# Two transformer blocks on one core: the feed forward's first product in contractions of 128 and 32 channels, value and gate paired, and a reordered opening

### Which function is being tuned?

```python
h1 = _ln(x, n1_g, n1_b)
x = _attn(h1, h1, q1, k1, v1, o1_w, o1_b, heads) + x
h2 = _ln(x, n2_g, n2_b)
x = _attn(h2, context, q2, k2, v2, o2_w, o2_b, heads) + x
h3 = _ln(x, n3_g, n3_b)
proj = h3 @ ff_w1 + ff_b1                       # 160 -> 1280
a, g = jnp.split(proj, 2, axis=-1)              # value, gate
ff = a * jax.nn.gelu(g, approximate=False) @ ff_w2 + ff_b2
x = ff + x
# second block
hs = _mha(x @ Wq, enc @ Wk, enc @ Wv)           # enc: context[:, :508]
out = (hs + ca_hs2) @ Wout + b_out + x          # ca_hs2: from context[:, 508:] and x
```

### What does the change do?

The buffer of the feed forward's input (`hF`) holds channels 0 to 127 in one plane and channels 128 to 159 twice in another, in partitions 0 to 31 and 32 to 63. `lnT` of that norm makes two transposes and four 32-column products with the identity, in place of four transposes. An `ffg` step takes both `misc` banks, for gate and value: first the 128-row products, in column tiles of 32, then the 32-row products with 128 columns, value in row tile 0 and gate in row tile 32, alternating. The `ffa` steps of TensorE are gone; VectorE reads the value two slots after the step. The weights are loaded as 128 rows and twice 32 rows, with no clearing of their buffer; gain and shift of this norm come by six small loads. In the opening, offsets of clears, loads and projections are other ones, and the first two chunks' maxima are 0.8 slots apart. The diff, cut to its core:

```diff
@@ offsets of the steps, in slots
-    "norm": 3,
+    "norm": 2,
...
-    "ffg": 17,
+    "ffg": 16.8,
     "ffg_by": 2.4,
-    "ffa": 25.4,
-    "ffa_by": -0.99,
     "gelu": 24.3,
     "gate": 31,
     "ff2": 34.5,
     "ff2_by": 1,
     "xT": 40.3,
-    "qt": 44.5,
+    "qt": 45,
...
-    "vtext": 3,
+    "vtext": 2,
...
+    "self_0": -40.5,
+    "self_1": -33.2,
+    "qk0_0": 3.4,
+    "qk1_0": 5.4,
+    "v_0": 9.3,
+    "qk0_1": 3.2,
+    "qk1_1": 5.4,
+    "v_1": 9.3,
+    "rows_0": -28.4,
+    "rows_1": -13,
+    "rows_by_0": 0.3,
+    "kctx_0": 12,
+    "kctx_by_0": 8.6,
+    "camq_0": 2.1,
+    "cakv_0": 9,
...
+    "context_0": -32.8,
+    "context_1": 10,
...
+    "context_4": 72,
...
+    "weights_0": -40,
+    "weights_1": -7,
+    "vones_0": -38,
+    "vones_1": -29.8,
+    "kones_0": -61,
+    "kones_1": -42,
+    "kones_2": -16,
+    "mx_early": 0,
+    "mx_step": 0.8,
...
+    "clear_Wv": -35.8,
+    "clear_hT2": -30.7,
+    "clear_ctxT2": -30.6,
+    "clear_oT0": -25,
+    "clear_oT1": -24.9,
+    "ffa_read": 2,
 }
-CLEARED = ("hT0", "qk", "v1", "kctx", "cakv", "ctxT0", "hT1", "q2", "Wq", "o1", "o2", "Wout", "ff1", "ctxT1", "v2", "Wv", "hT2", "ctxT2", "oT0", "oT1")
-CLEARED_AT = dict(zip(CLEARED, (-60, -60, -60, -44, -43.9, -43.8, -43.7, -43.6, -43.5, -43.4, -43.3, -43.2, -34.9, -31, -30.9, -30.8, -30.7, -30.6, -25, -24.9)))
+CLEARED = sorted(("hT0", "qk", "v1", "kctx", "cakv", "ctxT0", "hT1", "q2", "Wq", "o1", "o2", "Wout", "ctxT1", "v2", "Wv", "hT2", "ctxT2", "oT0", "oT1"), key=lambda name: AT["clear_" + name])
...
@@ Plan
+            if c < 2:
+                ends[c], steps[c] = ends[c] - AT["mx_early"], AT["mx_step"]
...
             self.plain(end + AT["ffg"] + AT["ffg_by"] * o, "ffg", b, o)
-            self.pe.append((end + AT["ffa"] + AT["ffa_by"] * o, ("ffa", b, o)))
-            self.dve.append((end + AT["ffa"] + 0.95 + AT["ffa_by"] * o, ("ffa", b, o)))
+            self.pe.append((end + AT["ffg"] - 0.01 + AT["ffg_by"] * o, ("ffa", b, o)))
+            self.dve.append((end + AT["ffg"] + AT["ffa_read"] + AT["ffg_by"] * o, ("ffa", b, o)))
...
@@ two_blocks
+        hF = sb("hF", [128, 2, N])
+        gain_ff, shift_ff = sb("gain_ff", [128, 2]), sb("shift_ff", [128, 2])
...
-        hT_no = {s[1:]: i for i, s in enumerate(s for s in plan.act if s[0] == "lnT" or s[0:2] == ("hi", "xT"))}
+        hT_no = {s[1:]: i for i, s in enumerate(s for s in plan.act if s[0] == "lnT" and s[1] < 2 or s[0:2] == ("hi", "xT"))}
...
-        N_FIRST, N_CTX, N_LATE, N_REST = 1 + 2 + 3, 3 + 2, 4 + 2, 4 + 2 + 3 + 4
+        N_FIRST, N_CTX, N_LATE, N_REST = 1 + 2 + 3, 3 + 2, 2 + 2, 4 + 2 + 3 + 3 + 6 + 3
...
-            for k in range(1, 3):
-                vectors(k, w_in)
+            vectors(1, w_in)
...
-                        sp.wait_ge(cleared, CLEARED_NO["ff1"])
-                        sp.dma_start(w_ff1[0:HALF, :, :], w["ff_w1"].rearrange("(c p) n -> p c n", c=2)).then_inc(w_rest, 16)
+                        sp.dma_start(w_ff1[:, 0, :], w["ff_w1"][0:128, :]).then_inc(w_rest, 16)
+                        for i in range(2):
+                            sp.dma_start(w_ff1[32 * i:32 * i + 32, 1, :], w["ff_w1"][128:D, :]).then_inc(w_rest, 16)
                         sp.dma_start(w_ff2[:, :, :], w["ff_w2"].rearrange("(j p) n -> p j n", p=128)).then_inc(w_rest, 16)
                         sp.dma_start(pick[:, :], w["pick"]).then_inc(w_rest, 16)
-                        with nc.allow_non_contiguous_dma(reason="a vector of a few hundred values, once"):
+                        with nc.allow_non_contiguous_dma(reason="vectors of a few hundred values, once"):
+                            for to, src in ((gain_ff, "n3_g"), (shift_ff, "n3_b")):
+                                sp.dma_start(to[:, 0:1], w[src][0:128].rearrange("(p o) -> p o", o=1)).then_inc(w_rest, 16)
+                                for i in range(2):
+                                    sp.dma_start(to[32 * i:32 * i + 32, 1:2], w[src][128:D].rearrange("(p o) -> p o", o=1)).then_inc(w_rest, 16)
...
-                    turn(bank, xn[norm_no[args] % 2], TT, 128)
+                    src = xn[norm_no[args] % 2]
+                    if k < 2:
+                        turn(bank, src, TT, 128)
+                    else:
+                        for t in range(TT):
+                            nc.tensor.transpose(bank[:, t * 128:(t + 1) * 128], src[:, t, 0:128], ident[:, :])
+                            for i in range(2):
+                                last = nc.tensor.matmul(bank[32 * i:32 * i + 32, N + t * 128:N + (t + 1) * 128], src[:, t, 128:D], ident[:, :],
+                                                        start=True, stop=True)
+                        last.then_inc(misc_full, 1)
...
-                elif name in ("ffg", "ffa"):
+                elif name == "ffa":
+
+                    continue
+                elif name == "ffg":
                     b, o = args
-                    bank = bank_for(*step)
+                    pair = (bank_for("ffa", b, o), bank_for(*step))
                     pe.wait_ge(*emptied_at("lnT", 2, b))
-                    src = hT[hT_no[2, b] % 3]
-                    for i in range(min(2, FJ - 2 * o)):
-                        col = (FF if name == "ffg" else 0) + (2 * o + i) * 128
-                        for c in range(2):
-                            last = project(bank[:, i * 256:(i + 1) * 256], w_ff1[:, c, col:col + 128], src[:, c, :],
-                                           start=(c == 0), stop=(c == 1))
-                    last.then_inc(misc_full, 1)
+                    src = hF
+                    blocks = min(2, FJ - 2 * o)
+                    for i in range(blocks):
+                        for h in range(2):
+                            col = FF * h + (2 * o + i) * 128
+                            project(pair[h][:, i * 256:(i + 1) * 256], w_ff1[:, 0, col:col + 128], src[:, 0, :], start=(i == 0), stop=False)
+                    for i in range(blocks):
+                        for h in range(2):
+                            col = FF * h + (2 * o + i) * 128
+                            last = nc.tensor.matmul(pair[h][:, i * 256:(i + 1) * 256], w_ff1[32 * h:32 * h + 32, 1, col:col + 128],
+                                                    src[32 * h:32 * h + 32, 1, :], start=False, stop=(i == blocks - 1))
+                            if i == blocks - 1:
+                                last.then_inc(misc_full, 1)
...
+                    if k == 2:
+                        nc.scalar.activation(hF[:, 0, :], bank[:, 0:N], ACT.Identity, bias=shift_ff[:, 0:1], scale=gain_ff[:, 0:1])
+                        nc.scalar.activation(hF[0:64, 1, :], bank[0:64, N:2 * N], ACT.Identity, bias=shift_ff[0:64, 1:2], scale=gain_ff[0:64, 1:2])\
+                            .then_inc(emptied["A"], 1)
+                        continue
```

More of the change, by code:

```diff
@@ L132 @@
     "self": 54.8,
-    "context": 10,
     "kctx": 12.5,
@@ L177 @@
     "fin": 11.7,
-}
-CLEARED = ("hT0", "qk", "v1", "kctx", "cakv", "ctxT0", "hT1", "q2", "Wq", "o1", "o2", "Wout", "ff1", "ctxT1", "v2", "Wv", "hT2", "ctxT2", "oT0", "oT1")
-CLEARED_AT = dict(zip(CLEARED, (-60, -60, -60, -44, -43.9, -43.8, -43.7, -43.6, -43.5, -43.4, -43.3, -43.2, -34.9, -31, -30.9, -30.8, -30.7, -30.6, -25, -24.9)))
+    "self_0": -40.5,
[13 more added lines that the diff above has]
+    "cakv_0": 9,
+    "vctx_0": 22,
+    "context_0": -32.8,
+    "context_1": 10,
+    "context_2": 30,
+    "context_3": 50,
+    "context_4": 72,
+    "context_5": 90,
+    "context_6": 110,
+    "context_7": 130,
+    "ident_bf": -21,
+    "lay_ctx": -36,
+    "lay_late": -28.5,
+    "weights_0": -40,
[7 more added lines that the diff above has]
+    "mx_step": 0.8,
+    "clear_hT0": -60,
+    "clear_qk": -59.99,
+    "clear_v1": -59.98,
+    "clear_kctx": -44,
+    "clear_cakv": -43.9,
+    "clear_ctxT0": -44.8,
+    "clear_hT1": -43.7,
+    "clear_q2": -38.1,
+    "clear_Wq": -43.5,
+    "clear_o1": -43.4,
+    "clear_o2": -43.3,
+    "clear_Wout": -43.2,
+    "clear_ctxT1": -28,
+    "clear_v2": -31.9,
+    "clear_Wv": -35.8,
[4 more added lines that the diff above has]
+    "ffa_read": 2,
+}
+CLEARED = sorted(("hT0", "qk", "v1", "kctx", "cakv", "ctxT0", "hT1", "q2", "Wq", "o1", "o2", "Wout", "ctxT1", "v2", "Wv", "hT2", "ctxT2", "oT0", "oT1"), key=lambda name: AT["clear_" + name])
 CLEARED_NO = {name: i + 1 for i, name in enumerate(CLEARED)}
@@ L204, in __init__ @@
         for b in range(B):
-            self.before_self(b, 20 * b - AT["self"] if b > 1 else (-40, -30.2)[b])
-            self.context(b, 20 * b - AT["context"] if b else -33)
+            self.before_self(b, 20 * b - AT["self"] if b > 1 else AT[f"self_{b}"])
+            self.context(b, AT[f"context_{b}"])
             self.after_self(b, 20 * (b + 1))
@@ L209, in __init__ @@
             self.last_blocks(b, self.first_slot["cam", b])
-        self.dve.append((-21, ("ident_bf",)))
-        self.act.append((-34, ("lay", "ctx")))
```

(31 more changed lines are left out.)

### Where does the old version spend its time?

One profiled execution on the slowest core, in us unless ns is written; L12 is line 12 of the kernel. 1 busy time (PEld: TensorE's weight loads), 2 busy tenths in 40 slices (PEclk: granted clock), 3 DMA queues, 4 the chain that ended last, 5 costly groups with the idle time before them and its releaser, 6 DMA issues.

```text
span 863.3 us, 24125 instructions
## 1 busy us (share of the span) xinstructions
PE 770.4 (89%) x9848; PEld 393.1 (46%) x9848; DVE 586.4 (68%) x1225; ACT 525.8 (61%) x1068; POOL 261.7 (30%) x292
## 2 busy tenths in 40 slices
PE   4679899979988888999999999989899998999996
PEld 2234444434433433444444444445445565555554
DVE  7465767658777667676767676776537657777782
ACT  3225666656556657767666676766775655566654
POOL 5543556544344211112112212131414221111111
PEclk8667999999999879999999999999999999999999
DMA  5463333433334021111111112100224334444410
GB/s 126 114 165 92 103 109 94 125 96 83 109 103 124 23 73 19 34 40 49 47 48 43 53 36 60 36 25 18 73 69 117 91 94 120 121 125 128 132 33 16
DMA packets 65765, 68.37 MB, mean 79 GB/s; under 512 B 16084, under 2 KB 59736, under 8 KB 63928
## 3 DMA queue, kind: packets, MB, share of 16 engines
q1 hardware_dynamic: 65128, 66.53, 28.1%
q10 hardware_dynamic: 528, 0.31, 0.1%
HBM read 46.61 MB, written 19.78 MB: 77 GB/s over the span
## 4 chain that ended last, share of the span: by engine, by line
PE 68%; DVE 18%; ACT 6%; issue 5%; DMA 1%; POOL 1%; SPq 1%; POOLq 0%; DVEq 0%; ACTq 0%
PE misc L799 26%; PE o_bank L1031 14%; PE mx_bank L977 12%; PE st_bank L1006 9%; DVE neg_max L1267 9%; ACT probs L1188 3%; DVE rest L1243 2%; PE misc L805 1%; PE misc L1042 1%; PE misc L955 1%; PE misc L956 1%; ACT hT L1083 1%; DVE x_sb L1249 1%; PE misc L989 1%; DVE ctx_sb L1329 1%
## 5 line engine op out<-in xcount | busy, mean ns | idle before, releaser
L1267 DVE TENSOR_REDUCE neg_max<-mx_bank 128x1 f32<-128x512 f32 (+3 forms) x640 | 412.2, 682 | 177.6 <-PE mx_bank L977 176.5
L1188 ACT ACTIVATE probs<-st_bank 128x512 f32<-128x512 f32 (+1 forms) x672 | 357.1, 570 | 181.3 <-PE st_bank L1006 179.6
L977 PE MATMUL mx_bank<-k_rows,q_rows 48*128 48x256 bf16 (+2 forms) x768 | 183.8, 352 | 33.0 <-DVE neg_max L1267 24.7
L1031 PE MATMUL o_bank<-probs,v_rows 128*32 128x256 f32 (+2 forms) x2688 | 178.1, 381 | 1.1 <-ACT probs L1188 1.0
L1006 PE MATMUL st_bank<-q_rows,k_rows 50*128 50x256 bf16 (+1 forms) x1216 | 150.3, 278 | 10.6 <-ACT probs L1188 9.5
L977 PEld LDWEIGHTS mx_bank<-k_rows,q_rows 48*128 48x128 bf16 (+1 forms) x768 | 49.9, 96 | 128.7 <-DVE neg_max L1267 91.1
L1006 PEld LDWEIGHTS st_bank<-q_rows,k_rows 50*128 50x128 bf16 (+1 forms) x1216 | 58.4, 98 | 101.1 <-issue 51.0
L1031 PEld LDWEIGHTS o_bank<-probs,v_rows 128*32 128x32 f32 (+1 forms) x2688 | 75.3, 112 | 63.1 <-issue 30.8
L799 PE MATMUL misc<-hT,w_ff 128*32 128x256 f32 x1280 | 79.0, 387 | 3.2 <-ACT hT L1083 3.2
L1399 POOL TENSOR_TENSOR ff_buf<-ff_buf 128x1280 f32<-128x1280 f32 x8 | 23.2, 2900 | 122.3 <-DVE ff_buf L1258 122.3
L799 PEld LDWEIGHTS misc<-hT,w_ff 128*32 128x32 f32 x1280 | 40.2, 111 | 31.5 <-issue 5.3
(11 more groups left out here) (129 smaller groups left out, 917.6 us busy)
## 6 DMA issues: line engine op xcount, KB each, us to landing
ctx_scr<-ff_buf SPq DMA_DIRECT2D x16, 384.0 KB, 3.6
k_rows<-ctx_scr SPq DMA_DIRECT2D x16, 240.0 KB
k_rows<-ctx_scr SPq DMA_DIRECT2D x24, 160.0 KB
kc_rows<-xT_scr SPq DMA_DIRECT2D x48, 80.0 KB
k_rows<-ctx_scr SPq DMA_DIRECT2D x8, 480.0 KB
qk_parts<-cakv_scr SPq DMA_DIRECT2D x8, 480.0 KB, 4.2
qk_scr<-qk_parts SPq DMA_DIRECT2D x16, 192.0 KB, 3.1
k_rows<-ctx_scr SPq DMA_DIRECT2D x8, 320.0 KB
```

What stands on the lines that cost most here:

```text
L977: last = nc.tensor.matmul(mx_bank[no % MX_BANKS][0:n_q, r * f.nk:(r + 1) * f.nk], q_of(f, b)[row:row + f.rows, slot, q0:q0 + n_q], k_of(f, ...
L1031: last = nc.tensor.matmul(o_bank[HW * k:HW * (k + 1), half_of * f.nq:(half_of + 1) * f.nq], v_tile(f, b, kt, ks, GH * g + k), probs[0:ks, ...
L1188: nc.scalar.activation(probs[:, u % P_RING, k, 0:2 * f.nq], bank[:, 0:2 * f.nq], ACT.Exp, scale=f.scale).then_inc(exp_done, 1)
L1267: nc.vector.tensor_reduce(neg_max[c % 2][0:f.n_q, col:col + f.per_bank], mx_bank[no % MX_BANKS][0:f.n_q, 0:f.per_bank * f.nk].rearrange("p ...
```

### How fast was the old version?

| what | value |
|---|---|
| time, median of 3 runs | 865.51 us (855.28 to 866.45) |
| profiled execution: its time, its span | 865.1 us, 863.3 us |
| TensorE matmul busy | 770.4 us (89% of the span) |
| VectorE busy | 586.4 us (68%) |
| ScalarE busy | 525.8 us (61%) |
| GpSimd busy | 261.7 us (30%) |
| mean granted TensorE clock | 0.954 of full speed |
| chain that ended last | PE 68%, DVE 18%, ACT 6%, issue 5% |
| first exponential's scores (`st_bank`) | 62.59 us after the start |

### Faster or slower?

New time over old: 1.048, so slower.

The changed kernel takes 901.2 us (median of 4 runs, 899.6 to 902.8), the kernel before 860.4 us beside it: a ratio of 1.048, 95% interval 1.041 to 1.055. It is slower, where faster was predicted. The profiled execution of the changed kernel spans 901.0 us, that of the kernel before 863.3 us.

A forecast was written before the change was run, and what follows sets the result against it. TensorE was taken to set the pace where the feed forward runs, busy 261.8 of 280 us. From 865.5 us, - 18 (pairing) + 2 (transposes) - 3 (opening) + 2 (banks) gave about 848 us, range 838 to 860.

The forecast's parts named there:

- TensorE time taken out there should come off the end nearly whole: Cross attention with the feed forward: TensorE, busy 261.8 of 280 us, sets the pace, so its savings shorten the kernel.
- If the 32-row float32 products pair as well, 4.6 us become 2.3: Feed forward's first product, second contraction: two row tiles side by side halve 4.6 us an element, saving 18 us over eight.
- about +0.2 us an element: Transposes of the feed forward's input: two of four go, two pairs of 128-column products come; 2 us in all.
- At 2.4 slots between steps these just fit: Feed forward steps holding both misc banks: the next step's wait for ScalarE's and VectorE's reads just fits; 2 us charged.
- The forecast's slower case: 32-row products do not pair, TensorE stands about 0.5 us at each of 24 steps: about 876 us; slower given chance 0.04.
- 3 us net: Opening: weights' clear dropped, a fill moved behind the first split, 4 us less what eight more sync-queue loads take back.

### Why was the prediction wrong?

**The main cause.** The prediction was 848 us, the kernel took 901.2 us. The pairing of value and gate needs both products at the same time, so the value products, which had stood behind the gate's, came ahead of the GELU. There they had been TensorE's work while ScalarE, with two table loads of 1.28 us and the GELU of 1.27 us, made no exponentials. With that order alone, put into the kernel before with its old products, and VectorE's reads of the value moved with it, it took 911.2 us, 1.056 of the time before (1.0505 to 1.0623). With the value products put back behind the gate's, and the pairing given up for it, the changed kernel took 875.5 us instead of 901.2. In the profiled executions the eight turns of cross attention took 366.1 us before, 402.1 after the change, 411.5 with the order alone in the old kernel and 375.1 with the value products put back.

**What the hole consists of.** The hole is the time that TensorE idles around the GELU. One turn of cross attention, with the feed forward of the element before it, went from 46.32 to 50.94 us, +4.62. To part the clock from the rest, a run of the changed kernel had the GELU replaced by a copy of the same size, which needs no table load; the turn of it that is used here kept the full clock:

| part, us per turn | from | value |
|---|---|---|
| new form of the products and transposes, at full clock | TensorE busy 43.51 before, 42.60 changed with the copy | -0.91 |
| half clock behind the hole | busy 44.00 changed, 42.60 with the copy | +1.40 |
| more waits for exponentials | 0.8 to 2.6 | +1.8 |
| more waits for the row maxima and their split into bf16 parts (VectorE) | maxima 1.0 to 1.4, split 0.8 new | +1.2 |
| waits for VectorE to empty the banks | new | +0.9 |
| longer wait for the normalised input | 0.4 to 0.6 | +0.2 |

The sum is 4.6. Seven of the eight turns of cross attention have a feed forward in them and grew by 4.6 to 6.1 us each, the other one by nothing; the eight together grew by 36.0 us, which is nearly all of the 37.7 us between the spans.

**ScalarE's table loads are over half of it.** With that copy for the GELU, the changed kernel took 879.4 us, 22 us less, and its cross attentions 378.5 us instead of 402.1; the kernel before, with the same replacement, took 1.001 of its time (0.9965 to 1.0054). So the two loads, 2.57 us a turn, had been hidden whole, and were laid bare by the order. The Trainium skill's page "ScalarE: Activation LUTs", section "What ACT_TABLE_LOAD costs", puts the load at about 1283 ns, and a switch with a drain at 2.66 us. The trace agrees on the load, 1.28 us; no drain shows beside it, since the GELU starts 1.30 us after its load does, and there the measurement decides. The rest is the same order without the table loads: 16 us above the kernel before remain, 12.4 of them in the cross attentions. There TensorE waits for VectorE's maxima and their split, which the value products had covered too, and for VectorE to empty the banks. How much each of these weighs is read from the one turn above and not shown by a run of its own.

**"TensorE time taken out there should come off the end nearly whole".** This is the step that failed. It took the share of busy time in 280 us of cross attention, 261.8 us, for a promise about each stretch of it. TensorE was busy under the GELU because the value products stood there. The change made them shorter and moved them, and the prediction priced only the first; it has no term for what ScalarE does in that stretch. The time taken out was overrated as well: 0.91 us a turn, an estimated 7 us over eight elements, where 16 were forecast.

**"If the 32-row float32 products pair as well, 4.6 us become 2.3".** To pair means that the 32-row products of value and gate, in two row tiles, run side by side. The mechanism held: eight paired 32-row instructions took 1.06 us, and four unpaired ones, in the kernel with the value products put back, 1.06 us too. The size was off: for two blocks of 128 channels of value and of gate, the second contraction took about 1.86 us and its paired replacement 1.06, where the forecast has half, 0.93. The 32-row products of an element take 2.75 us instead of 2.3. From the timelines, an element's steps went from 9.2 to 7.5 us, 1.7 us less instead of 2.3. The Trainium skill's page "TensorE: Matmul & The Clock Gate", section "Why this matters for your kernels", has it that a single product 32 rows deep takes as long as one 128 deep, and that the gain is the concurrency of tiles; on the concurrency the trace agrees, in the 1.06 us for four and for eight.

**The new transposes, "about +0.2 us an element".** They cost +0.58: four transposes took 0.63 us, two with four 32-column products 1.21 us, up to the start of the next product.

**"At 2.4 slots between steps these just fit".** This was said of the two banks that each feed forward step takes, and of the reads by ScalarE and VectorE that the next step waits for; 2 us were charged. The waits cost TensorE 0.39 and 0.47 us an element, 0.9 in all, 7 us over eight elements. The forecast's slower case, 876 us, gave them 12 us, and had the 32-row products not pair at all. It was right to fear the banks, but they are the smaller price. The greater one is that the product which needs both results at once can't stand behind the GELU. The wait does not need the pair: with the order alone in the old kernel, where each step takes one bank, the same wait is 1.0 us.

**The opening, "3 us net".** Counted were 4 us of clears and fills taken from ahead of the first split in VectorE's queue, less what eight more loads take back; in the traces it is six more loads (six small ones for two, three of the weights for one). That split's residue, what the bf16 part leaves over, starts at 14.33 us instead of 17.12. The first attention scores start at 53.21 us instead of 59.49 (62.59 us, given for the kernel before, is the second group of them), and the self attentions end 1.2 us earlier in the profiled executions. Among the profiles, kernels with the old opening start the first scores between 56.9 and 61.3 us and end the self attentions between 283.3 and 294.1 us; those with the new one start them between 50.8 and 53.2 us and end between 286.6 and 289.9. So the opening itself is shorter, but by the end of the self attentions the gain is lost in that spread; why stays open. It is not part of the loss.

### What carries over to other kernels?

Before an operation is moved or shortened, look at what it lies under: a step of the busiest engine may be the only work that hides a long stretch of another one, here two table loads and a GELU. A high busy share over a stage says that such cover was found, not that the engine will find other work when it goes. A form that needs two results at once also fixes their order, and that order has to be priced by itself; putting the order alone into the old kernel is a short edit and measures just that.

### What did the hardware show that was not expected?

The clock fell after no long stop. In the turn of the changed kernel that took 50.94 us, four waits, with one more of 0.21 us, sum to 3.4 us between 512.5 and 519.4 us, none longer than 1.24 us, with products between them; the granted clock was still 1.00 there. From 519.40 to 522.90 us TensorE was busy for 3.48 of 3.50 us at a mean granted clock of 0.69, the lower of its two levels (1.2 GHz) for most of it; a group of sixteen products took 1.94 us there and 1.07 us elsewhere. The windows view, after:

```profile
519.40:522.90 3.50, 3.48 (x42) 1.46 (x44) 2.03 (x4) 1.97 (x4) 0.00 (x0) 0.69 0.14 37
```

Before the change the granted clock was 1.00 over the whole of the same turn. With a copy for the GELU in the changed kernel, waits of about 2 us stayed in that place, and it was 1.00 in five of seven such turns. In one of the others it was 0.50 from 551 to 554 us, although that turn had no table loads: TensorE had waited 0.56, 0.21 and 0.77 us between 545.8 and 548.3 us, as in the turns that kept the full clock. So the longer waits go with a lower clock in every turn, 0.90 to 0.97 in the changed kernel; what decides it in a turn of the shorter waits is not shown.
